# A selective-scan plus FFN kernel: another order of ScalarE's work in the first round, and an earlier copy of raw dt in later rounds

### What is the reference?

```python
# x: (4, 512, 512), 16 states, dt rank 16, inner width 1792
xp = einsum('bld,rd->blr', x, x_proj_w)            # dt_in (16), B (16), C (16)
dt = softplus(einsum('blr,dr->bld', dt_in, dt_proj_w) + dt_proj_b)
dA = exp(dt[..., None] * -exp(A_log))
dBx = dt[..., None] * B[:, :, None, :] * x[..., None]
h_t = dA_t * h_(t-1) + dBx_t                       # along the sequence
y_t = sum_n h_t[n] * C_t[n] ;  y = y + D * x
x2 = layernorm(x + y)
g, u = x2 @ (gate_wq * gate_scale).T, x2 @ (up_wq * up_scale).T   # integer weights
out = layernorm(x2 + (silu(g) * u) @ (down_wq * down_scale).T)
```

### What was edited?

In rounds without an FFN, that is round 0, ScalarE does `exps` of a slot before it takes x_proj's output and C, where it did them after. In rounds with an FFN it takes the raw dt before `exps` of the slot, where it did so at the slot's end. The 13 weight casts move from slots 0, 1, 2, 3, 6 to 12, 14, 15 of round 0 to slots 0, 1, 2, 6 to 11, 14, 15 and, two of them, slot 0 of round 1. GpSimd adds x2 (`plus_x2`) in slots 2 and 3, not 1 and 2. The arrival of x_tok is counted in two semaphores, one for each buffer.

```diff
-CONVERT_AT = (0, 1, 2, 3, 6, 7, 8, 9, 10, 11, 12, 14, 15)
-
-PLUS_AT = {1: 0, 2: 1}
+CONVERT_AT = (0, 1, 2, 6, 7, 8, 9, 10, 11, 14, 15, 16, 16)
+
+PLUS_AT = {2: 0, 3: 1}
...
+        x_in = sems("x_in0", "x_in1")
...
-                sp.dma_start(x_tok[:, q % 2], x_tok_of(q)).then_inc(x_in, 16)
+                sp.dma_start(x_tok[:, q % 2], x_tok_of(q)).then_inc(x_in[q % 2], 16)
...
-                    if r == 0 and s in CONVERT_AT:
-                        load_weights(CONVERT_AT.index(s) + NST)
+                    for i, at in enumerate(CONVERT_AT):
+                        if at == NS * r + s:
+                            load_weights(i + NST)
...
-                    if (r, s - 1) in XP_AT:
+                    if ffn and (r, s - 1) in XP_AT:
                         take_xp(XP_AT[r, s - 1], F[bank("xp", XP_AT[r, s - 1], 0)])
                     if ffn and s == 1:
                         high_x(r - 1, 0)
-                    if (r, s - 1) in XP_AT:
+                    if ffn and (r, s - 1) in XP_AT:
                         take_c(XP_AT[r, s - 1], F[bank("xp", XP_AT[r, s - 1], 0)])
...
+                    if ffn and (r, s) in DT_AT:
+                        take_z(DT_AT[r, s], 0)
+                        take_z(DT_AT[r, s], 1)
                     if j + 1 < NS * NU:
                         if s == NS - 1:
                             act.wait_ge(dt_set, 2 * r + 4)
                         exps(j + 1)
+                    if not ffn and (r, s - 1) in XP_AT:
+                        take_xp(XP_AT[r, s - 1], F[bank("xp", XP_AT[r, s - 1], 0)])
+                        take_c(XP_AT[r, s - 1], F[bank("xp", XP_AT[r, s - 1], 0)])
...
-                    if (r, s) in DT_AT:
+                    if not ffn and (r, s) in DT_AT:
                         take_z(DT_AT[r, s], 0)
                         take_z(DT_AT[r, s], 1)
                     if (r, s) in SOFTPLUS_AT:
                         softplus(SOFTPLUS_AT[r, s])
...
-                    if r == 0 and s in CONVERT_AT:
-                        convert(CONVERT_AT.index(s))
+                    for i, at in enumerate(CONVERT_AT):
+                        if at == j:
+                            convert(i)
...
-                pool.wait_ge(x_in, 16 * q + 16)
+                pool.wait_ge(x_in[q % 2], 16 * (q // 2) + 16)
```

More of the change, by code:

```diff
@@ L176, in build @@
         B_dram = nc.dram_tensor("B_rows", (3, NS, TU), fp32, kind="Internal").ap()
-        const_in, scale_in, D_in, dsc_in, x_in, al_in, b_out, xw_in, id_in = sems(
-            "const_in", "scale_in", "D_in", "dsc_in", "x_in", "al_in", "b_out", "xw_in", "id_in")
+        const_in, scale_in, D_in, dsc_in, al_in, b_out, xw_in, id_in = sems(
+            "const_in", "scale_in", "D_in", "dsc_in", "al_in", "b_out", "xw_in", "id_in")
         xc_in = sems("xc_in0", "xc_in1")
+        x_in = sems("x_in0", "x_in1")
         b_in = sems("b_in0", "b_in1", "b_in2", "b_in3")
```

### What does the profiler show before the change?

The page is one execution under the profiler, slowest core; times in us unless marked ns, Lnnn a source line. Parts: engine busy times, 40 slices in busy tenths (PEclk is TensorE's granted clock), DMA queues, the critical chain, the costliest instruction groups (busy, mean ns, idle before and its releaser), DMA issues.

```text
span 609.1 us, 10613 instructions
## 1 busy us (share of the span) xinstructions
PE 512.2 (84%) x3535; PEld 381.8 (63%) x3535; DVE 539.2 (89%) x620; ACT 452.7 (74%) x896; POOL 482.6 (79%) x430
## 2 busy tenths in 40 slices
PE   6646669879897899879897999888997889889995
PEld 4434447754686457754686557764786459755772
DVE  3889899799899999999999998999999999998233
ACT  4798966986689946996689946997599747982341
POOL 2878759797989979897989979798899978892140
PEclk8655678999899998999899897999999999989998
DMA  6979103001221113111221112021111111000000
GB/s 213 377 274 321 42 19 104 28 26 36 71 71 53 34 37 81 50 62 36 71 71 53 35 37 70 18 69 36 36 37 53 34 36 36 26 11 0 1 37 36
DMA packets 22921, 41.71 MB, mean 68 GB/s; under 512 B 3265, under 2 KB 7617, under 8 KB 22866
## 3 DMA queue, kind: packets, MB, share of 16 engines
q1 hardware_dynamic: 21776, 40.85, 20.0%
q10 hardware_dynamic: 1090, 0.17, 0.2%
HBM read 36.68 MB, written 4.33 MB: 67 GB/s over the span
## 4 chain that ended last, share of the span: by engine, by line
ACT 39%; PE 35%; issue 13%; DVE 9%; DMA 2%; POOL 1%; SPq 0%; DVEq 0%; ACTq 0%; POOLq 0%
ACT psE L498 17%; PE psF L378 15%; PE psH L366 8%; PE psF L431 5%; ACT L498 4%; DVE acc L811 4%; ACT sg L552 4%; ACT sg L559 3%; ACT L559 3%; PE psF L386 2%; ACT hp L574 2%; DVE stage L854 2%; DVE h L797 1%; DMA x_chan<-in_x_chan 1%; ACT L526 1%
## 5 line engine op out<-in xcount | busy, mean ns | idle before, releaser
L797 DVE TENSOR_TENSOR_SCAN h<-psE,dBx 128x1024 f32<-128x1024 f32 x128 | 292.2, 2283 | 16.3 <-issue 7.2
L684 POOL TENSOR_TENSOR dBx<-u_chan,Bb 128x1024 f32<-128x1024 f32 x126 | 297.6, 2363 | 5.7 <-DMA Bb<-B_rows 3.8
L498 ACT ACTIVATE psE<-dt_chan,A 128x255 f32<-128x255 f32 x512 | 211.7, 465 | 14.9 <-DVE h L797 14.6
L366 PE MATMUL psH<-ident,h 128*128 128x128 f32 x1024 | 154.5, 292 | 45.9 <-DVE acc L811 40.0
L811 DVE SCALAR_TENSOR_TENSOR acc<-psH,C_tok,acc 128x512 f32<-128x512 f32 x240 | 167.0, 737 | 8.8 <-PE psH L366 8.5
L366 PEld LDWEIGHTS psH<-ident,h 128*128 128x128 f32 x1024 | 122.8, 150 | 77.4 <-DVE h L797 52.6
L378 PE MATMUL psF<-xh,wu 128*128 128x256 f16 x448 | 111.2, 290 | 29.7 <-DVE stage L854 14.3
L378 PE MATMUL psF<-xl,wu 128*128 128x256 f16 x448 | 110.9, 289 | 0.0
L431 PE MATMUL psF<-wd,hp 128*128 128x512 f16 x448 | 103.2, 379 | 0.5
L378 PE MATMUL psF<-xh,wg 128*128 128x256 f16 x448 | 100.5, 273 | 2.8 <-ACT sg L552 2.1
L378 PE MATMUL psF<-xl,wg 128*128 128x256 f16 x448 | 100.4, 272 | 0.0
(11 more groups left out here) (106 smaller groups left out, 465.1 us busy)
## 6 DMA issues: line engine op xcount, KB each, us to landing
Bb<-B_rows SPq DMA_DIRECT2D x63, 256.0 KB, 3.2
x_chan<-in_x_chan SPq DMA_DIRECT2D x8, 512.0 KB, 3.8
x_tok<-in_x SPq DMA_DIRECT2D x8, 512.0 KB, 5.1
out_y<-yb SPq DMA_DIRECT2D x16, 256.0 KB, 2.0
stage<-in_wg SPq DMA_DIRECT2D x2, 896.0 KB, 10.0
stage<-in_wu SPq DMA_DIRECT2D x2, 896.0 KB, 9.2
hp<-in_wg SPq DMA_DIRECT2D x2, 896.0 KB, 8.7
hp<-in_wu SPq DMA_DIRECT2D x2, 896.0 KB, 8.9
```

The source lines that it names most:

```text
L366: last = nc.tensor.transpose(H[c][:, k * P:(k + 1) * P], h[:, j % 4, k, c * P:(c + 1) * P], ident[:])
L498: nc.scalar.activation(E[:, j % 2, k, 1:TU], dt_chan[:, q % 3, k, 1:TU], ACT.Exp, scale=A[:, k, n:n + 1]).then_inc(dA_ready, 1)
L684: nc.gpsimd.tensor_tensor(dBx[:, j % 4], u_chan[:, q % 2], Bb[:, j // 2 % 4, j % 2:j % 2 + 1, :].to_broadcast([P, KC, TU]), ALU.mult).then ...
L797: nc.vector.tensor_tensor_scan(h[:, j % 4].rearrange("p k t -> p (k t)"), E[:, j % 2].rearrange("p k t -> p (k t)"), dBx[:, j % 4].rearran ...
```

### How fast was the old version?

| what | before |
|---|---|
| time, median of three runs | 610.84 us |
| the profiled execution's own time | 610.85 us |
| its span | 609.1 us |
| DVE (VectorE) busy | 539.2 us, 89% |
| PE (TensorE) busy | 512.2 us, 84% |
| POOL (GpSimd) busy | 482.6 us, 79% |
| ACT (ScalarE) busy | 452.7 us, 74% |
| mean granted TensorE clock | 0.927 |
| scan, L797, 128 of them | 2283 ns each |
| exps, L498, 512 activations | 465 ns each |
| dBx, L684, 126 of them | 2363 ns each |
| a cast of a gate or up chunk, L584, by ScalarE's timeline | 1.67 us |
| a softplus with its two table loads (36.34 to 39.98), by ScalarE's timeline | 3.64 us |

### What did the forecast say?

The prediction took VectorE to set the pace, losing time only in named gaps. From 610.8 us it took 4.6 us for round 0 and 4.5 us for rounds 1 to 5, giving 601.7 us, range 598.5 to 606.5.

### What happened to the run time?

Change in run time: -2.6%.

| what | before | after |
|---|---|---|
| time, median (lowest to highest) | 610.58 us (609.43 to 610.95) | 593.82 us (593.01 to 598.66), five runs each |
| ratio, 95% interval | | 0.9739 (0.9719 to 0.9758) |
| the profiled execution's own time, span | 610.85, 609.1 us | 598.66, 596.9 us |
| DVE, PE, ACT, POOL busy | 539.2, 512.2, 452.7, 482.6 us | 538.4, 510.9, 453.6, 482.6 us |
| idle of VectorE before scans, before adds (page, part 5) | 16.3, 8.8 us | 9.1, 3.5 us |

The kernel became 16.8 us faster, against a forecast of 9.1. Work is the same to within 1.3 us on every engine; what went is waiting on VectorE.

The account below looks back on a forecast made before the run.

Parts of the forecast that it names:

- What bounds the kernel: Where the change acts, VectorE sets the pace: scan and two adds fill about 3.5 us a slot; losses only in named gaps.
- Round 0, 4.6 us: Round 0: nearly all of VectorE's four waits before scans, 5.2 us, go; 0.6 us is left, so 4.6 us gained.
- Its split: Round 0: waits come from exponentials held behind x_proj's output (3.41 us) and from 1.67 us of cast before each softplus.
- The casts moved into round 1: Round 1: the casts put there fit into ScalarE's wait for the first normalisation.
- five rounds at 1.1 us would be 5.5 us; I take 4.5: Rounds 1 to 5: raw dt copied first frees the first FFN tile about 1.1 us earlier; 4.5 us gained.
- other waits in a round may take some back: Rounds 1 to 5: the reason given for taking 4.5 us in place of 5.5 us.
- The exponentials end later but in time: Rounds 1 to 5: behind the raw dt copy, exponentials end later, but about 0.3 us before their scan needs them.
- The way to a slower time: Slot 3, five rounds: copy waits for TensorE ahead of the exponentials, scans 1.5 us late, 613 us; slower given 3%.
- The x2 addition and the split semaphore cost nothing: GpSimd's later x2 addition and the split semaphore should cost nothing; no gain or loss booked.

### Why the prediction fell short

The forecast was 601.7 us, 9.1 us faster, 4.6 us of it from round 0 and 4.5 us from the later rounds; the kernel ran in 593.8 us.

**The main cause.** TensorE stood idle for some 1.1 us in front of the first FFN tile of rounds 1 to 5, waiting for a copy that ScalarE made too late. That idle time also took the granted clock to half (1.2 GHz in place of 2.4 GHz) for 13 to 24 of the slot's 24 matmuls behind it. Copying raw dt first removed both. By the starts of the scans in the trace of 593.13 us (x2 added in its old slots), rounds 1 to 5 gave 13.1 us: 7.35 us at VectorE's wait just ahead of the scan of slot 4 and 5.74 us at a second wait before that of slot 8. With the earlier copy alone the kernel was 10.4 us faster. In the changed kernel, 1.15 us of idle time put back before that tile gave 606.9 us; nearly the same delay (1.0 us) filled with unused matmuls gave 597.6 us, with the clock at full speed for those tiles.

By the Trainium skill, "TensorE: Matmul & The Clock Gate", part 1, half speed is the engine's default state and activity is what releases the full clock. The two runs agree with it: after the idle time the stretch of tiles had a granted clock of 0.66, with work in its place 1.00.

**What bounds the kernel: right.** The forecast said that VectorE sets the pace and loses time only in named gaps. Each engine's busy time stayed within 1.3 us, and the gain was gaps of VectorE that closed.

**Round 0, 4.6 us: right.** It took the four waits of 1.11, 1.75, 0.71 and 1.66 us and left 0.6 us. This part alone made the kernel 5.1 us faster. Its split was right too: with the casts back in their old slots the waits before scans 3 and 12 stayed away, and those before scans 6 and 15 came back with 1.76 and 1.19 us. The casts moved into round 1 cost nothing: ScalarE finished them and still waited 0.57 us for the normalisation.

**Later rounds, "five rounds at 1.1 us would be 5.5 us; I take 4.5": the step that failed.** The mechanism was right and its start was sized rightly, since the tile did start 1.1 us earlier. The term was mis-sized: it gave 13.1 us, 8.6 us more than the 4.5, in two ways.

- The tiles were taken to run at the speed they had. In the kernel before they ran partly at half clock, 24 matmuls in 4.3 us in round 2; after, they took 2.6 us. The earlier start of 1.1 us and the shorter tiles of 1.7 us make 2.8 us on TensorE's path. The sign was in the trace before: matmuls of 0.42 us just behind the idle time, 0.27 us elsewhere. In round 5, where all 24 ran at half clock, the wait that this caused was 2.29 us, and 2.41 us came back there alone; one round had been taken as the measure for five.
- A gain was booked at the wait of slot 4 alone. What is left of the 2.8 us, 1.5 us, went down a second chain on ScalarE, the drains of up and gate tiles, silu and the exponentials behind it in ScalarE's list, to a wait of 0.9 to 1.2 us before the scan of slot 8 in rounds 2 to 5. It was gone in every one of them; in round 1 it fell from 3.06 to 1.48 us. The discount for "other waits in a round may take some back" pointed the wrong way.

**The exponentials end later but in time: right in rounds 2 to 5, not in round 1 of the profiled execution.** ScalarE waited 0.21 and 0.28 us for the two halves of raw dt in round 2, and the exponentials ended 0.37 us before the scan of slot 3 (the forecast had 0.3 us). The way to a slower time that the forecast named, the copy waiting for TensorE and the scan of slot 3 1.5 us late behind it in five rounds (613 us; its own terms, 610.8 - 4.6 + 7.5, give 613.7), did occur once. In round 1 of the profiled execution of 598.66 us the eight raw dt matmuls ran at half clock, 3.78 us in place of 1.99. Timelines of ScalarE and VectorE:

```profile
88.27 0.58 ACT L522 COPY dt_chan<-psF 128x512 f32<-128x512 f32 x1 [1.56 <-PE psF L404]
89.97 0.58 ACT L522 COPY dt_chan<-psF 128x512 f32<-128x512 f32 x1 [1.12 <-PE psF L404]
90.45 1.67 ACT L500 ACTIVATE psE<-dt_chan,A 128x255 f32<-128x255 f32 x4
```

```profile
92.21 2.29 DVE L806 TENSOR_TENSOR_SCAN h<-psE,dBx 128x1024 f32<-128x1024 f32 x1 [1.82 <-POOL dBx L699]
```

The exponentials ended at 92.12, just before the scan; its dBx was ready at 81.80 us, and the one that the bracket names is a later state's. The scan lost 1.9 us there. The kernel with the old order of the copies, in the same state of the clock, lost 1.7 us at slot 4 of that round instead.

**The x2 addition and the split semaphore cost nothing: right for the first,** since with x2 added in the old slots the kernel took 593.4 us, the same as the changed kernel. The semaphore was not tried alone.

### What carries over to other kernels?

An idle gap on TensorE in front of dense matmuls can cost more than its length, here 2.8 us for 1.1 us of gap: look at the granted clock and the duration of single matmuls right behind the gap, and count what they would save at full speed. When a copy frees a bank that TensorE waits for, put it ahead of work that has slack, and follow the gain down every chain that leaves the late engine, not only to the first wait. Where a bracket names a releaser, look also for what else ended just then: here dBx was named and the exponentials were meant. Price each repetition from its own row, as here the five rounds had waits of 0.9 to 2.3 us in the same slot, and do not tie the longest to its round: it stood in round 5 of the kernel before and in round 4 of two others (2.48 us with the new order in round 0 alone, 2.44 us with the idle time put back).

### What did the runs show of the hardware?

- The granted clock fell very soon behind a short gap. With 1.15 us of idle time put back, the second matmul behind it in round 2 already took 0.40 us, and later ones 0.42, against 0.27 us at full clock. In the kernel before it was the sixth in round 2 and the tenth in round 1. Before that gap TensorE had had shorter ones, one of 0.59 us among them. With the gap filled, those shorter gaps alone did not take the clock down at these tiles in rounds 2 to 5.
- Counted over rounds 1 to 5 of all eight traces: in the 14 rounds with a gap of 1.12 to 1.18 us in front of the first tile, 13 to 24 of the 24 matmuls behind it ran at half clock. In 23 of the 26 rounds without the gap none did. The other three are round 1 of the changed kernel and of the one with round 0 alone changed, where the raw dt matmuls ahead of the tiles already ran at half clock, and round 3 of the kernel with the casts in their old slots. So the gap is not the only way down, and what took the clock down there stays open.
- One kernel can differ by 5 us between executions (593.01 to 598.66 us), and the two traces differ where the clock does. In the profiled execution of the changed kernel (598.66 us) it was at half for most of 80 to 96 us; the kernel that differs in the x2 slots only (593.13 us) had full clock there. Columns as in the stretches above, first the one, then the other:

```profile
80.00:88.00 8.00, 7.18 (x30) 6.04 (x31) 6.32 (x7) 4.10 (x11) 6.92 (x7) 0.57 0.11 38
88.00:96.00 8.00, 8.00 (x40) 5.67 (x39) 5.19 (x5) 5.13 (x12) 6.18 (x4) 0.58 0.29 95
```

```profile
80.00:88.00 8.00, 6.92 (x47) 5.43 (x48) 7.40 (x8) 6.12 (x16) 7.04 (x7) 1.00 0.13 36
88.00:96.00 8.00, 8.00 (x76) 7.34 (x74) 8.00 (x9) 6.77 (x19) 7.63 (x6) 1.00 0.30 100
```

  There the slots 2 and 3 of round 1 lost 3.1 us where the other lost nothing, and the gains at slots 4 and 8 were 0.2 and 0 us in place of 1.3 and 1.6. What decides between the two in a given execution stays open.
